# Query projections as three products of split operands, and an earlier load of expert weights

**Profile.** How to read it: one execution, slowest core, us unless ns; L and a number is a source line. 1 busy time by engine, 2 the same in 40 slices (tenths; PEclk the granted TensorE clock), 3 DMA queues, 4 the chain that set the end, 5 groups by cost and what they waited for, 6 DMA issues and landing times.

```text
span 381.6 us, 10534 instructions
## 1 busy us (share of the span) xinstructions
PE 359.5 (94%) x4033; PEld 267.7 (70%) x4042; DVE 246.7 (65%) x740; ACT 246.6 (65%) x513; POOL 139.1 (36%) x138
## 2 busy tenths in 40 slices
PE   8899999999999999999977599899999999999996
PEld 7554456845557684687554479787888888898795
DVE  1754444458688787888899386859765865454244
ACT  1457665553367775777874788789987895565630
POOL 0550000004276788654666586625321120021000
PEclk9999999999999999999999699999999999999999
DMA  8953579779997566289605000000000000000000
GB/s 267 367 168 122 184 169 178 183 191 255 240 287 185 139 161 138 76 195 199 142 0 202 20 1 3 0 2 1 2 30 0 2 1 2 27 3 2 28 0 29
DMA packets 58229, 40.06 MB, mean 105 GB/s; under 512 B 36693, under 2 KB 55517, under 8 KB 57924
## 3 DMA queue, kind: packets, MB, share of 16 engines
q1 hardware_dynamic: 51480, 34.79, 34.9%
q10 hardware_dynamic: 6699, 4.60, 4.1%
HBM read 21.65 MB, written 17.73 MB: 103 GB/s over the span
## 4 chain that ended last, share of the span: by engine, by line
PE 82%; DVE 6%; ACT 5%; DMA 3%; issue 2%; DVEq 0%; SPq 0%; ACTq 0%
PE ps L1250 14%; PE ps L1052 9%; PE ps L1090 8%; PE ps L1128 8%; PE ps L1036 4%; PE ps L1030 4%; PE ps L1233 4%; PE ps L1112 4%; PE ps L1235 3%; PE ps L1234 3%; PE ps L1006 3%; PE ps L995 3%; PE ps L1092 2%; DMA RP<-in_ew 2%; PE ps L1154 2%
## 5 line engine op out<-in xcount | busy, mean ns | idle before, releaser
L450 POOL TENSOR_TENSOR RS<-RS,mx 128x1232 f32<-128x1232 f32 x16 | 35.9, 2249 | 80.2 <-DVE mx L819 80.2
L1250 PEld LDWEIGHTS ps<-RE,RP 128*128 128x128 f32 x512 | 60.6, 192 | 3.3 <-issue 1.6
L1250 PE MATMUL ps<-RE,RP 128*128 128x128 f32 x512 | 61.8, 275 | 0.1
L701 ACT ACTIVATE RP<-ps,RL 128x512 f32<-128x512 f32 x64 | 43.7, 685 | 20.6 <-PE ps L1235 20.1
L940 DVE SCALAR_TENSOR_TENSOR x<-ps,RL,x 128x128 f32<-128x128 f32 x128 | 36.0, 343 | 29.7 <-PE ps L1250 28.1
L1090 PE MATMUL ps<-keysA,qT 128*128 128x512 f32 (+1 forms) x96 | 43.2, 531 | 1.4 <-DVE RS L813 1.4
L454 POOL TENSOR_TENSOR RS<-RS,fac 128x1232 f32<-128x1232 f32 x16 | 36.0, 2249 | 18.0 <-DVE fac L829 17.4
L1128 PE MATMUL ps<-outV,RT 128*128 128x128 f32 (+1 forms) x320 | 38.8, 276 | 0.9 <-DVE x L873 0.9
L1128 PEld LDWEIGHTS ps<-outV,RT 128*128 128x128 f32 (+1 forms) x320 | 37.2, 192 | 3.0 <-issue 1.8
L1052 PEld LDWEIGHTS ps<-RP 64*32 64x32 f32 x2048 | 24.5, 106 | 19.4 <-issue 17.5
L1052 PE MATMUL ps<-RP 64*32 64x108 f32 x2048 | 37.2, 259 | 0.4 <-issue 0.2
(11 more groups left out here) (152 smaller groups left out, 687.9 us busy)
## 6 DMA issues: line engine op xcount, KB each, us to landing
skew_scratch<-RP SPq DMA_DIRECT2D x64, 216.0 KB, 3.8
RS<-skew_scratch SPq DMA_DIRECT2D x64, 154.0 KB, 4.3
vo_scratch<-RW ACTq DMA_DIRECT2D x1, 2464.0 KB
outV<-vo_scratch SPq DMA_DIRECT2D x4, 576.0 KB, 4.9
x<-in_x SPq DMA_DIRECT2D x4, 256.0 KB, 9.5
RE<-in_ew SPq DMA_DIRECT2D x1, 1024.0 KB, 4.8
RP<-in_ew SPq DMA_DIRECT2D x1, 1024.0 KB, 6.9
out<-x SPq DMA_DIRECT2D x4, 256.0 KB, 2.1
```

The costliest lines, as they stand in the source:

```text
L450: nc.gpsimd.tensor_tensor(s_heads(t), s_heads(t), wide(mx, t), ALU.subtract).then_inc(sm_sub, 1)
L701: nc.scalar.activation(ehT[:, k, :], ps[:, e1_bank(g, k), :], ACT.Silu, bias=eb1[:, k:k + 1]).then_inc(eh_done, 1)
L1250: last = nc.tensor.matmul(ps[:, e2_bank(g, e), D * k:D * k + D], ehT[:, 2 * e + i, P * k:P * k + P], ew2[:, 2 * e + i, :], start=(i == 0), ...
```

**Old kernel.**

| | before |
|---|---|
| time, median of 3 runs | 383.34 us (382.96 to 384.02) |
| profiled execution, its own time | 383.52 us |
| span in the profile | 381.6 us |
| TensorE (PE) busy | 359.5 us, 94% |
| VectorE (DVE) busy | 246.7 us, 65% |
| ScalarE (ACT) busy | 246.6 us, 65% |
| GpSimd (POOL) busy | 139.1 us, 36% |
| share of PE in the chain that ended last | 82% |

**Reference program.**

```python
hq = (q @ Wq).reshape(Bq, Lq, D_K, N_HEADS)
head_r = (_pos_emb(rpos) @ Wr).reshape(-1, D_V, N_HEADS)
attn = jnp.einsum('bidn,bjdn->bijn', hq, hk)
b_full = jnp.einsum('bidn,jdn->bijn', hq, head_r)
attn = attn + jnp.take_along_axis(b_full, idx[None, :, :, None], axis=2)
attn = softmax((attn + bias terms) / sqrt(128), axis=2)     # then values, gate, Wo, residual, layer norm
x = x + attention(layernorm(x))
x = x + quantized_ffn(layernorm(x))                          # int8-like activations, ternary weights
x = x + gelu_context_block(layernorm(x))
x = x + top2_of_8_experts(layernorm(x))                      # silu(t @ ew1 + eb1) @ ew2 + eb2
```

**Modification.**

- The 32 projections of `ha` and `hb` become three fp32r products each: high weights by high queries, high weights by low queries, low weights by high queries. ScalarE makes the high parts (`wq_hi` once, `q_hi` per group), GpSimd the low ones (`wq_lo`, `q_lo`). Queries lie in a ring of two groups. The first projection now waits for `wq_lo` and `q_lo` too. The content term in `c` still reads the plain queries.
- The load of `ew1` is issued behind the last band, ahead of the small late loads, on a semaphore of its own; before it was issued behind the last product of `c` and behind the load of `ew2`, and both were waited for together. `sp0` moves to a later place in ORDER.
- In the quantized feed-forward the factor 1/127 is folded into an earlier instruction: one small VectorE instruction fewer in each `fi` and `fg`.
- ORDER is rearranged all through. Its first steps and the stretch around `sp0`:

```diff
--- before.py
+++ after.py
@@ -96,7 +96,12 @@
         outV = sb("outV", [P, KCH * VR * D])
         mov = sb("mov", [J, NJG], BF16)
         stat = sb("stat", [J, T, P], BF16)
+        with nc.sbuf_tensor("wq_lo", [P, 1024], F32R) as wq_lo:
+            pass
         RM = sb("RM", [P, NH * D])
+        wq_hi = sb("wq_hi", [P, 1024], F32R)
+        q_hi = sb("q_hi", [P, 2, GT * P], F32R)
+        q_lo = sb("q_lo", [P, 2, GT * P], F32R)
         vbc = sb("vbc", [P, 1])
         ident = sb("ident", [P, P])
         gbc = sb("gbc", [P, D])
@@ -216,9 +221,10 @@
 
 
         in_x = [sem(f"in_x{g}") for g in range(GROUPS)]
-        in_r, in_a, in_wq, in_ctx, in_wv, in_wk, in_wo, in_ffn, in_small, in_first, in_const, in_mask, in_late, in_experts = (
-            sem(f"in_{n}") for n in ("r", "a", "wq", "ctx", "wv", "wk", "wo", "ffn", "small", "first", "const", "mask", "late", "experts"))
+        in_r, in_a, in_wq, in_ctx, in_wv, in_wk, in_wo, in_ffn, in_small, in_first, in_const, in_mask, in_late, in_ew1, in_ew2 = (
+            sem(f"in_{n}") for n in ("r", "a", "wq", "ctx", "wv", "wk", "wo", "ffn", "small", "first", "const", "mask", "late", "ew1", "ew2"))
         pe_job, act_job, dve_job = sem("pe_job"), sem("act_job"), sem("dve_job")
+        wq_less, wq_high, qh_done, ql_done = sem("wq_less"), sem("wq_high"), sem("qh_done"), sem("ql_done")
         two_done, two_act, two_dve, qt_done, q_out, mean_done = sem("two_done"), sem("two_act"), sem("two_dve"), sem("qt_done"), sem("q_out"), sem("mean_done")
         const_done, wpart_done, wsum_done, mask_done, quant_done, wqT_ready, wq_ready, hw_ready, vo_out, q_done, ln0_done = (
             sem(n) for n in ("const_done", "wpart_done", "wsum_done", "mask_done", "quant_done", "wqT_ready", "wq_ready", "hw_ready", "vo_out", "q_done", "ln0_done"))
@@ -382,6 +388,8 @@
                     if kind in do:
                         do[kind](n)
 
+                sp.wait_ge(bd_done, UNITS)
+                load(ew1, "ew1", in_ew1)
                 load(ctxT2, "ctxT", in_late)
                 load(ctxJ[0:J], "ctxJ", in_late)
                 for ap, name in ((rw1, "rw1"), (rb1, "rb1"), (rw2, "rw2"), (eb1, "eb1"), (eb2[0:E, :], "eb2"), (iota, "iota")):
@@ -389,10 +397,7 @@
                 sp.dma_start(rb2, d["rb2"].partition_broadcast(P)).then_inc(in_late, 16)
 
                 sp.wait_ge(c_done, 3 * T)
-                load(ew2, "ew2", in_experts)
-
-                sp.wait_ge(bd_done, UNITS)
-                load(ew1, "ew1", in_experts)
+                load(ew2, "ew2", in_ew2)
                 for g in range(GROUPS):
                     sp.wait_ge(acc_done, (g + 1) * E)
                     sp.dma_start(out[:, tiles(g), :], x[:, tiles(g), :]).then_inc(stored, 16)
@@ -422,7 +427,14 @@
                     link(nc.gpsimd.memset(qtok[:, :, 0:1], 1.0))
                     first_rstd(0)
                     pool.wait_ge(in_wq, 16 * 2)
-                    nc.gpsimd.tensor_tensor(wq, wq, wq0, ALU.subtract).then_inc(wq_ready, 1)
+                    nc.gpsimd.tensor_tensor(wq, wq, wq0, ALU.subtract).then_inc(wq_less, 1)
+                    pool.wait_ge(wq_high, 1)
+                    nc.gpsimd.tensor_tensor(wq_lo[:, :], wq, wq_hi[:, :].bitcast(F32), ALU.subtract).then_inc(wq_ready, 1)
+                    low_queries(0)
+
+                def low_queries(g):
+                    pool.wait_ge(qh_done, g + 1)
+                    nc.gpsimd.tensor_tensor(q_lo[:, g % 2, :], qT[:, tiles(g), :].rearrange("p t a -> p (t a)"), q_hi[:, g % 2, :].bitcast(F32), ALU.subtract).then_inc(ql_done, 1)
 
                 def first_rstd(g):
                     pool.wait_ge(ln0_done, g + 1)
@@ -469,6 +481,7 @@
                 def sp_step(i):
 
                     pool.wait_ge(sp_hi, i + 1)
+                    pool.wait_ge(c_done, 3 * T)
                     h = ew1_half(i)
                     nc.gpsimd.tensor_tensor(ew1_lo[:, h], ew1[:, h], ew1_hi[:, h].bitcast(F32), ALU.subtract).then_inc(sp_done, 1)
 
@@ -480,7 +493,7 @@
                     pool.wait_ge(out6, use6["rn", g] + 1)
                     nc.gpsimd.tensor_tensor(tsplit[:, 1, g % 2, :], tT, tsplit[:, 0, g % 2, :].bitcast(F32), ALU.subtract).then_inc(tl_done, 1)
 
-                do = {"pre": pre, "qs": qs_step, "wt": wt_step, "mx": mx_step, "nm": nm_step, "xb": xb_step, "yn": yn_step, "sp": sp_step, "rn": rn_step}
+                do = {"pre": pre, "qs": qs_step, "qn": low_queries, "wt": wt_step, "mx": mx_step, "nm": nm_step, "xb": xb_step, "yn": yn_step, "sp": sp_step, "rn": rn_step}
                 for kind in ("ya", "fs", "gs", "rs"):
                     do[kind] = lambda g, kind=kind: inverse_std(norms[kind, g], g)
                 for kind, n in steps:
@@ -506,8 +519,20 @@
                     for j in range(0, JOB_Q, 2):
                         act.wait_ge(pe_job, j + 1)
                         table_half(nc.scalar.copy, j).then_inc(act_job, 1)
+                        if j == JOB_Q - 6:
+                            act.wait_ge(wq_less, 1)
+                            nc.scalar.copy(wq_hi[:, :], wq).then_inc(wq_high, 1)
                     act.wait_ge(qt_done, 1)
                     nc.scalar.copy(qT[:, tiles(0), :], bank4(0)).then_inc(q_out, 1)
+                    high_queries(0)
+
+                def high_queries(g):
+                    if g >= 2:
+                        n = (g - 1) * GT - 1
+                        act.wait_ge(full6, use6["ha", n] + 1)
+                        act.wait_ge(full7, use7["hb", n] + 1)
+                    act.wait_ge(q_out, g + 1)
+                    nc.scalar.copy(q_hi[:, g % 2, :], qT[:, tiles(g), :].rearrange("p t a -> p (t a)")).then_inc(qh_done, 1)
 
                 def first_of_two(kind):
                     def step(n):
@@ -524,6 +549,7 @@
                 def qn_step(g):
                     act.wait_ge(qt_done, g + 1)
                     nc.scalar.copy(qT[:, tiles(g), :], bank4(turn_bank("qn", g, 0))).then_inc(q_out, 1)
+                    high_queries(g)
 
                 def ha_step(n):
 
@@ -648,7 +674,7 @@
 
                 def sp_step(i):
 
-                    act.wait_ge(in_experts, 16 * 2)
+                    act.wait_ge(in_ew1, 16)
                     nc.scalar.copy(ew1_hi[:, ew1_half(i)], ew1[:, ew1_half(i)]).then_inc(sp_hi, 1)
 
                 def gn_step(g):
@@ -849,11 +875,10 @@
                     s = tiles(g)
                     dve.wait_ge(fn_done, g + 1)
                     link(nc.vector.tensor_reduce(out=am[:, s], in_=xf, axis=AX.X, op=ALU.max, apply_absolute_value=True))
-                    link(nc.vector.tensor_scalar(am[:, s], am[:, s], 1e-5, None, ALU.max))
-                    link(nc.vector.reciprocal(inv[:, s], am[:, s]))
-                    nc.vector.tensor_scalar(inv[:, s], inv[:, s], 127.0, None, ALU.mult).then_inc(xi_done, 1)
+                    link(nc.vector.tensor_scalar(am[:, s], am[:, s], 1e-5, 1.0 / 127.0, ALU.max, ALU.mult))
+                    nc.vector.reciprocal(inv[:, s], am[:, s]).then_inc(xi_done, 1)
                     for k in range(2):
-                        last = nc.vector.tensor_scalar(dq[:, k, s], am[:, s], wmean[:, k:k + 1], 1.0 / 127.0, ALU.mult, ALU.mult)
+                        last = nc.vector.tensor_scalar(dq[:, k, s], am[:, s], wmean[:, k:k + 1], None, ALU.mult)
                     last.then_inc(dq_done, 1)
 
                 def fg_step(t):
@@ -863,10 +888,9 @@
                     nc.vector.scalar_tensor_tensor(h, ps[:, 1, :], dq[:, 1, one], h, ALU.mult, ALU.mult).then_inc(hid_done, 1)
                     dve.wait_ge(hid_done, t + 1)
                     link(nc.vector.tensor_reduce(out=hm[:, one], in_=h, axis=AX.X, op=ALU.max, apply_absolute_value=True))
-                    link(nc.vector.tensor_scalar(hm[:, one], hm[:, one], 1e-5, None, ALU.max))
-                    link(nc.vector.reciprocal(hinv[:, one], hm[:, one]))
-                    nc.vector.tensor_scalar(hinv[:, one], hinv[:, one], 127.0, None, ALU.mult).then_inc(hs_done, 1)
-                    nc.vector.tensor_scalar(hdq[:, one], hm[:, one], wmean[:, 2:3], 1.0 / 127.0, ALU.mult, ALU.mult)
+                    link(nc.vector.tensor_scalar(hm[:, one], hm[:, one], 1e-5, 1.0 / 127.0, ALU.max, ALU.mult))
+                    nc.vector.reciprocal(hinv[:, one], hm[:, one]).then_inc(hs_done, 1)
+                    nc.vector.tensor_scalar(hdq[:, one], hm[:, one], wmean[:, 2:3], None, ALU.mult)
 
                 def fd_step(t):
                     dve.wait_ge(full7, use7["fd", t] + 1)
@@ -1023,17 +1047,22 @@
                     turn_free(turn[("qw", 0), 0])
                     nc.tensor.matmul(ps[:, turn_bank("qw", 0, 0), 0:3], ones, wsum[:, 0:3], start=True, stop=True).then_inc(wsum_done, 1)
 
+                def project_queries(bank, g, k):
+                    pe.wait_ge(ql_done, g + 1)
+                    cols = slice(P * k, P * k + P)
```

(14 more changed lines are left out.)

**Effect.** Change in run time: -1.4%.

The kernel after takes 378.18 us (median of 3 runs, 377.82 to 378.23), against 383.34 us before: ratio 0.9864, 95% interval 0.9846 to 0.9882, so 5.2 us less. The forecast was 371.5 us with a range from 366 to 377.5 us; the direction held, the size was under half of it, and the time lies outside the range.

A forecast was written before the change was run, and what follows sets the result against it. The prediction took TensorE to bound the kernel where the change acts. Its sum was 383.3 - 11.5 - 5 + 2.5 + 2.5 = 371.8 us, rounded to 371.5 us, with a range from 366 to 377.5 us.

The forecast's parts named there:

- 5 us for this part: At the wait for the first expert weights, 6.88 us in the chain: loading them early was estimated to remove 5 us.
- 0.36 us per projection, 11.5 us together: In the 32 query projections: three fp32r products (0.69 us) replace one fp32 product (1.05 us), giving back 11.5 us together.
- The start, 2.5 us later: At the start: making low weights and low queries delays the first projection by about 2.5 us.
- The loss of 2.5 us on VectorE between 180 and 203 us: Softmax of the last tiles, VectorE busy 21.1 of 23 us: it won't speed up, so 2.5 us of gain is lost.
- TensorE bounds the kernel where the change acts: TensorE busy 359.5 of 381.6 us, 82% of the chain, at 9 tenths or more between 20 and 160 us.
- The way to a slower end: VectorE and band DMAs run late, saved TensorE time becomes gaps, GpSimd waits cost more: about 386 us; chance of slower 0.05.
- The folded 1/127: In the quantized feed-forward: the instructions left out are worth well under 1 us.

**Why the prediction was wrong in size, point by point.**

**The main cause of the measured gain.** Before, ScalarE waited for the first expert weights with the last exponential behind it, and 23.8 us lay between the last content product and the first expert product; after, it is 19.5 us. That is 4.3 of the 5.2 us. With the early load alone in the old order the kernel took 378.56 us, against 378.18 us with the whole change, and had the same 19.5 us there. The prediction estimated 5 us for this part, from the 6.88 us for which the load stands in the chain. Mechanism and size were right. Part of what came back is the clock: eight products behind TensorE's pause took 2.08 us before, at a granted clock of 0.50, and 1.06 us at 1.00 with the early load. What the prediction did not say is that the new order, which puts the split of these weights behind the last exponential, does the same by itself: with the load put back to its late place the kernel took 377.52 us.

**The step that failed: 0.36 us per projection, 11.5 us together.** The prediction took 1.05 us for an fp32 projection from the chain, and three steps of 0.23 us, 0.69 us, for the three fp32r products, from an expert set in the same chain. The two are not measured alike. The 1.05 us hold the change from and to the small band products; from start to start the 32 projections of that trace take 0.85 to 1.06 us each, so this one is at the dear end. The set of 0.69 us had no such change beside it. The chain of the kernel before had the like beside the like:

```profile
227.44 0.40 PE ps L1233
227.83 0.23 PE ps L1234
228.07 0.23 PE ps L1235
228.30 0.86 PE ps L1195 x2
```

Here three fp32r products take 0.86 us where the work changes, and 0.69 us where it does not; an fp32 product of the same shape (L1195), with no such pause, takes 0.86 us. Stream with stream, the split saves 0.17 us, and changed work with changed work (1.05 less 0.86) 0.19 us: 5.4 to 6.1 us for 32. The trace after shows it at the projections, as the timeline from 28 us on:

```profile
28.28 0.50 PE L1053 MATMUL ps<-q_hi,wq_hi 128*128 128x512 f32 x1
28.62 0.40 PE L1054 MATMUL ps<-q_lo,wq_hi 128*128 128x512 f32 x1
28.85 0.39 PE L1055 MATMUL ps<-q_hi,wq_lo 128*128 128x512 f32 x1
29.08 0.40 PE L1053 MATMUL ps<-q_hi,wq_hi 128*128 128x512 f32 x1
29.31 0.39 PE L1054 MATMUL ps<-q_lo,wq_hi 128*128 128x512 f32 x1
29.54 0.39 PE L1055 MATMUL ps<-q_hi,wq_lo 128*128 128x512 f32 x1
29.86 0.60 PE L1081 MATMUL ps<-RP 64*32 64x108 f32 x32
```

Two projections occupy TensorE from 28.28 to 29.86 us, 0.79 us each. Summed over all of them, from each record's start to the start of the next without the idle time, 32 projections took 30.9 us before and 26.2 us after, 0.96 and 0.82 us each: 4.7 us, not 11.5. Both prices were off, the fp32 one too high and the fp32r one too low. The stretch from the first band to the last became shorter by 4.2 us. With 4.7 us in place of 11.5 us and every other term as it stood, the sum is 378.6 us, against a measured 378.18 us. That it comes so near is in part luck, as the other terms were each off by up to 0.8 us and cancel. (The forecast's own terms add up to 371.8 us; 371.5 us is not what they give.)

The Trainium skill, in "FP8 and Floating Point Precision", section "TensorE Precision Notes", says that a true fp32 product takes four passes through the array. If each pass moves one column per cycle of 2.4 GHz, four passes of 512 columns are 0.853 us, an estimate from that page's count; the trace agrees with 0.86 us for the stream of fp32 records, and the 0.23 us of an fp32r product is near one such pass, 0.213 us. By the page's count three passes in place of four would win a quarter; the trace shows a fifth, 0.69 us for 0.86 us.

**The start, 2.5 us later: right in size, with some luck.** The prediction said that the first projection waits for the low weights and the low queries. It started at 18.76 us instead of 16.61 us, because high weights, low weights and low queries are made one behind the other before it, and the first band came 2.4 us later. Not foreseen was that the granted clock falls behind the pause of 3.25 us, which costs about 1.6 us more; against it, the new order has two projections before the first band where the old one had three.

**The loss of 2.5 us on VectorE between 180 and 203 us: 1.7 us, and not for the reason given.** The prediction expected the softmax of the last tiles to hold back the gain. The stretch from the last band to the last content product grew by 1.7 us, and VectorE was busy for 21.1 of 23 us there before and after. But all four kernels in the new order show 40.5 to 41.5 us there and all four in the old one 38.7 to 39.0 us, whatever their projections: it goes with the order and not with how much sooner the bands end. Which step of the order costs it stays open. Saved time was lost in the band stage too. With one product per projection in place of three, 12.5 us less of TensorE's work, the bands took only 2.4 us less and the kernel 376.47 us instead of 378.18 us. So most of a saving of 11.5 us, had it been there, would not have arrived in this order either: that TensorE bounds the kernel where the change acts held for little more than the saving that was made.

**The way to a slower end: real, but not in this kernel.** The prediction had it that a new order and new waits could eat the gain, at 386 us. With the split alone in the old order the kernel took 385.7 us (two executions), against 383.2 us beside it: the first band 3.1 us later, the bands 2.1 us shorter, and 1.6 us more in the stage of the expert weights, whose load took 8.31 instead of 6.88 us. In the new order and with the early load, plain projections took 385.0 us and split ones 378.18 us. With the early load in all of them, the old order took 378.56 us with plain projections and 381.5 us with split ones, so the split alone and the new order alone both cost time, and the two together give nothing that can be measured over the early load.

**The folded 1/127: forecast at well under 1 us, which holds as a bound.** From the first expert product to the end the kernels with the new order and the fold take 153.5 us, the others 154.2 to 154.3 us; fold and order were not separated.

**What to carry to other kernels.**

Compare two forms of an operation by the same measure: start to start of records, with the same neighbours, in both; a step of the chain that ends in a wait or a change of work is dearer than one in a stream. A gain in a stage arrives only as far as the next engine's fixed order lets it: cut the stage more than the change does, once, and see how much comes out. When a change carries an early load, a new order and a cheaper product, try each alone, since two of them may remove the same wait, and one may only pay for the other.

**What the runs showed of the hardware that was not expected.**

A pause of TensorE near the start is paid for twice. After 3.25 us of idle time (and 0.61 us before them) the first split projection starts at 18.76 us at full speed, but from 19.79 us on the records are 0.63 us long instead of 0.40 us:

```profile
19.53 0.46 PE L1053 MATMUL ps<-q_hi,wq_hi 128*128 128x512 f32 x1
19.79 0.63 PE L1054 MATMUL ps<-q_lo,wq_hi 128*128 128x512 f32 x1
20.22 0.63 PE L1055 MATMUL ps<-q_hi,wq_lo 128*128 128x512 f32 x1
20.64 2.25 PE L1019 MATMUL ps<-RS 128*128 128x308 f32 x4
```

The four records of L1019 take 2.25 us; the like of them before took 1.20 us. Two stretches of the kernel after show the granted clock (the number ahead of the last two):

```profile
18.00:23.00 5.00, 4.24 (x18) 2.69 (x26) 1.22 (x1) 1.79 (x3) 1.85 (x3) 0.67 0.49 152
```
```profile
24.00:30.00 6.00, 6.00 (x125) 4.04 (x131) 3.75 (x16) 4.26 (x11) 1.26 (x2) 1.00 0.47 166
```

A mean of 0.67 over 5 us means that the lower level of 1.2 GHz was held for about 3.3 us of them, which costs 1.6 us of work; before, the clock was 1.00 there. The other kernels with the split show the same, 0.50 to 0.66 from 18 to 23 us behind a pause of 3.25 or 3.26 us. The kernel after with fp32 projections had its pause of 3.46 us later, up to 25.1 us, and the lower clock came later too, 0.66 from 25 to 30 us. So the price of a late start is the wait and the clock behind it. The early load shows the other side, in the timeline before and then with the early load alone:

```profile
215.17 2.08 PE L1185 MATMUL ps<-RL 77*128 77x128 f32 x8 [3.72 <-ACT RL L662]
```
```profile
210.68 1.06 PE L1185 MATMUL ps<-RL 77*128 77x128 f32 x8
```

With TensorE's pause of 3.72 us gone, the same eight products took half the time, and the clock of the stretch from 203 to 221 us rose from 0.81 to 1.00.
